# Experts' second choices finish the output rows: two tile phases in place of a combining stage

## What was changed

Rows are kept by rank of the choice. A token's best expert gets a row with three things: x1 plus the shared expert's output (`0:D`), an id and a probability, and the normed row (`best_rows`, 516 floats wide). Its second expert gets the normed row, the token's number and a probability (`second_rows`, 260 floats). The id in the best row is the place of the token's second row. Two experts share a region, one growing from its start and the other from its end. The tiles of best experts come first: their result times the probability plus the sum beside the row is scattered to `sums`, at the place of the second row. The tiles of second experts then load the row and the sum, and scatter finished rows to the output. There is no third stage. Each half has 80 tiles, so there are 80 pairs in all. Rings for rows and results are 8 pairs deep (4 before).

Around this, in the first stage: the shared expert's gate and up products are made transposed (weights stationary, 512 tokens moving), which takes the transposes of `inner` away; the low part of `inner` is made on GpSimd; the softmax is worked out per block by tanh; VectorE operations on two tiles of 256 columns become one. The empty rows of DRAM are filled near the start and not after the count. The down product of the experts takes three float32r passes with split weights (one float32 matmul before), which needs the down weights split (`wd_hi`, `wd_lo`) before the second stage and the low part of its operand made on VectorE (`inner_rest`). The table has 22 steps (13 before). The core of the diff:

```diff
     J = S // P
-    NT = T // P
-    TILES = TOP * NT + E
-    PAIRS = TILES // 2
     REGION = T + P
-    ROW = D + 4
+    ROWS = E // 2 * REGION
+    HALF = 2 * (-(-(T // P + E - 1) // 8) * 4)
+    PAIRS = HALF
+    TILES = 2 * PAIRS
     GU = KC * 2 * F
     NOWHERE = 2 ** 30
     W = 16
-    assert D == KC * P and F == P and D == 2 * F and TOP * NT % 2 == 0 and E == B and E % 2 == 0 and TILES <= 2 * P and GU == 2 * D
-    rows = nc.dram_tensor("expert_rows", (E * REGION + P, ROW), F32, kind="Internal").ap()
-    results = nc.dram_tensor("expert_results", (TOP * T, D), F32, kind="Internal").ap()
+    SLOTS = 4
+    RING = 8
+    META0, H2, META1, ROW = D, D + 4, 2 * D + 4, 2 * D + 8
+    assert D == KC * P and F == P and D == 2 * F and E == B and E % 2 == 0 and GU == 2 * D and B == 16
...
+    best_rows = nc.dram_tensor("best_rows", (ROWS, META1), F32, kind="Internal").ap()
+    second_rows = nc.dram_tensor("second_rows", (ROWS, ROW - H2), F32, kind="Internal").ap()
+    sums = nc.dram_tensor("sums", (ROWS, D), F32, kind="Internal").ap()
     x_blocks = x.rearrange("b (j p) d -> p b j d", p=P)
-    out_blocks = out.rearrange("b (j p) d -> p b j d", p=P)
-    result_blocks = results.rearrange("(k b j p) d -> p k b j d", k=TOP, b=B, p=P)
+    out_rows = out.rearrange("b s d -> (b s) d")
...
+            def fill(rows, at, end, semaphore):
+                regions = rows.rearrange("(g r) d -> r g d", r=REGION)
+                nowhere = fill_rows[:, None, at:end].to_broadcast([P, E // 2, end - at])
+                sp.dma_start(regions[0:P], nowhere).then_inc(semaphore, W)
+                sp.dma_start(regions[REGION - P:REGION], nowhere).then_inc(semaphore, W)
+            wait_apart(sp, const_ready, 1)
+            fill(second_rows, H2, ROW, filled)
+            fill(best_rows, 0, META1, filled)
             wait_apart(sp, attn_lo, 3)
             wait_apart(sp, ffn_lo, 3)
...
-            sp.dma_start(rows[E * REGION:E * REGION + P, :], fill_rows[:]).then_inc(filled, W)
-            wait_apart(sp, fill_ready, 1)
-            regs = [sp.alloc_register(f"row_reg{m}") for m in range(4)]
-            with sp.Fori(0, E // 4) as e:
-                sp.load(regs, fill_at[0:1, bass.ds(4 * e, 4)])
-                for at in [sp.snap(r, min_val=0, max_val=E * REGION) for r in regs]:
-                    sp.dma_start(rows[bass.ds(at, P), :], fill_rows[:]).then_inc(filled, W)
-            wait_apart(sp, filled, W * (E + 1))
-            for p in range(2):
-                wait_apart(sp, sent1[p], W * J * B // 2)
-                wait_apart(sp, sent2[p], W * J * B // 2)
-            wait_apart(sp, tab_ready, 1)
-            regs += [sp.alloc_register(f"row_reg{m}") for m in range(4, 8)]
...
-            for w in range(4):
-                wait_apart(sp, by_sent[w], W * 2 * PAIRS // 4)
-            wait_apart(sp, tab_ready, 1)
-            def load_results(b, w, n):
-                if known(n, 1):
-                    wait_apart(sp, both_added, J * b - 3 * J)
-                for k in range(TOP):
-                    sp.dma_start(res[:, w, k], result_blocks[:, k, b, :, :]).then_inc(res_in[w], W)
-            for w in range(4):
-                load_results(w, w, 0)
-            with sp.Fori(1, B // 4) as i:
...
+            def load_best(q, r, at):
+                for h in range(2):
+                    sp.dma_start(ring[:, 2 * r + h, 0:META1], best_rows[bass.ds(at[h], P), :]).then_inc(rows_in[r], W)
+            def load_second(q, r, at):
+                for h in range(2):
+                    sp.dma_start(ring[:, 2 * r + h, H2:ROW], second_rows[bass.ds(at[h], P), :]).then_inc(rows_in[r], W)
+            def load_sums(q, r, at):
+                for h in range(2):
+                    sp.dma_start(ring[:, 2 * r + h, 0:D], sums[bass.ds(at[h], P), :]).then_inc(sums_in[r], W)
+            for i in range(2):
+                at = starts_of(8 * i)
+                for m in range(4):
...
+            for g in range(2):
+                at = starts_of(P + 8 * g)
+                for m in range(4):
+                    wait_apart(sp, by_sent[4 * g + m], 2 * W * n)
+                    load_second(8 * n + 4 * g + m, 4 * g + m, at[2 * m:2 * m + 2])
+            for g in range(2):
+                at = starts_of(P + 8 * g)
+                for m in range(4):
+                    load_sums(8 * n + 4 * g + m, 4 * g + m, at[2 * m:2 * m + 2])
+            with sp.Fori(n + 1, 2 * n) as i:
+                for g in range(2):
+                    at = starts_of(16 * i + 8 * g - 16 * n + P)
+                    for m in range(4):
+                        wait_apart(sp, by_sent[4 * g + m], 2 * W * i)
+                        load_second(8 * i + 4 * g + m, 4 * g + m, at[2 * m:2 * m + 2])
+                        load_sums(8 * i + 4 * g + m, 4 * g + m, at[2 * m:2 * m + 2])
+            for r in range(RING):
+                wait_apart(sp, by_sent[r], 2 * W * 2 * n)
...
             def shared_down_of(k, j):
-                pe.wait_ge(innerT_ready, J * k + j + 1)
-                if known(k, 1) or j:
-                    pe.wait_ge(shared_added, J * k + j)
-                three_passes(dn[:, 0:D], lambda a, c: innerT[a][:, j % 2, c * P:(c + 1) * P],
+                if j == 0:
+                    pe.wait_ge(innerT_ready, 2 * k + 2)
+                at = (j % 2) * D
+                three_passes(shared_out[j // 2][:, at:at + D], lambda a, c: innerT[a][:, c, j * P:(j + 1) * P],
                              lambda b, c: wshd[b][:, c, :]).then_inc(dn_done, 1)
-            def inner_transposes(k, j):
-                pe.wait_ge(inner_ready, J * k + j + 1)
-                if j:
-                    pe.wait_ge(innerT_ready, J * k + j)
-                transposes(cb, 0, [inner[:, j % 2, c * P:(c + 1) * P] for c in range(KC)], th_done)
...
-                def shared_gate_up(j):
-                    if known(k, 1) or j >= 2:
-                        pe.wait_ge(inner_ready, J * k + j - 1)
-                    three_passes(shared_bank[j % 2][:], lambda a, c: h2T[a][:, c, j * P:(j + 1) * P],
-                                 lambda b, c: wsh[b][:, c, :]).then_inc(gu_done, 1)
+                def shared_gate(c):
+                    if c:
+                        pe.wait_ge(silu_ready, 2 * k + 1)
+                    elif known(k, 1):
+                        pe.wait_ge(shared_added, 2 * k)
+                    three_passes(gu[:], lambda a, i: wsh[a][:, i, c * P:(c + 1) * P],
+                                 lambda b, i: h2T[b][:, i, :]).then_inc(gate_done, 1)
+                def shared_up(c):
+                    if c:
+                        pe.wait_ge(inner_ready, 2 * k + 1)
+                    elif known(k, 1):
+                        pe.wait_ge(shared_added, 2 * k - 1)
+                    three_passes(dn[:], lambda a, i: wsh[a][:, i, D + c * P:D + (c + 1) * P],
+                                 lambda b, i: h2T[b][:, i, :]).then_inc(up_done, 1)
...
-                                     down_w_flat[:, bass.ds(at[h], D)], start=True, stop=True)
+                    last = three_passes(bdn[p][:, h * D:(h + 1) * D], lambda a, c: b_innerT[a][:, p, h * P:(h + 1) * P],
+                                        lambda b, c: down_parts[b][:, bass.ds(at[h], D)], depth=1)
                 last.then_inc(bdn_done, 1)
...
+            def inner_hi(k, c):
+                act.wait_ge(inner_ready, 2 * k + c + 1)
+                if known(k, 1):
+                    act.wait_ge(dn_done, J * k)
+                act.activation(innerT[0][:, c, :], inner[:, c, :], ACT.Copy).then_inc(innerT_hi, 1)
...
+                def gated_inner(c):
+                    dve.wait_ge(silu_ready, 2 * k + c + 1)
+                    dve.wait_ge(up_done, 2 * k + c + 1)
+                    if known(k, 1):
+                        dve.wait_ge(innerT_ready, 2 * k + c - 1)
+                    dve.tensor_tensor(inner[:, c, :], dn[:], act_s[:, c, :], ALU.mult).then_inc(inner_ready, 1)
+                def add_shared(g):
+                    dve.wait_ge(dn_done, J * (k - 1) + 2 * g + 2)
+                    two = ring[:, J * mt + 2 * g:J * mt + 2 * g + 2, 0:D]
+                    dve.tensor_tensor(two, two, shared_out[g][:].rearrange("q (j d) -> q j d", j=2),
+                                      ALU.add).then_inc(shared_added, 1)
...
+            dve.wait_ge(count_done, 2)
+            rows_of = misc[0:1, :].rearrange("q (a k t) -> q a k t", a=2, k=TOP)
+            dve.tensor_copy(starts[:], misc[0:1, 0:TOP * P]).then_inc(tab_ready, 1)
+            dve.tensor_copy(weights_at[:].rearrange("q (k t) -> q k t", k=TOP), rows_of[:, 1, :, 0:HALF]).then_inc(tab_ready, 1)
             for e in range(0, E - POOL_SPLITS, 2):
-                if e == 2:
-                    dve.wait_ge(count_done, 2)
-                    dve.tensor_copy(table[:], misc[0:1, :]).then_inc(tab_ready, 1)
                 dve.wait_ge(w_hi_ready, e // 2 + 1)
```

(112 more changed lines are left out.)

948 lines of the change are left out of this document (462 added, 486 removed).

## The computation

```python
a = tanh(xn @ WA.T); b = xn @ WB.T; g = sigmoid(xn @ Wg.T + bg); dx = xn @ WD.T + bD
h_t = a_t * h_{t-1} + b_t                       # along the 512 tokens
x1 = x + (h @ WC.T) * g + dx * (1 - g)
h2 = layernorm(x1)
shared = (silu(h2 @ shared_gate) * (h2 @ shared_up)) @ shared_down
probs = softmax(h2 @ router); topk_probs, topk_idx = top_k(probs, 2)
routed = sum over the two chosen e: prob_e * ((silu(h2 @ gate_e) * (h2 @ up_e)) @ down_e)
out = x1 + routed + shared
```

## The kernel as it stood

| what | value |
|---|---|
| time, median of 3 (range) | 781.3 us (778.25 to 783.77) |
| profiled execution: its own time | 781.42 us |
| profiled execution: span | 779.4 us |
| busy TensorE (PE) / VectorE (DVE) | 607.3 us (78%) / 541.3 us (69%) |
| busy ScalarE (ACT) / GpSimd (POOL) | 322.0 us (41%) / 370.4 us (48%) |
| DMA | 96.90 MB, mean 124 GB/s |

### One profiled run, no edit

One profiled execution on the slowest core, in us unless ns is written; L12 is line 12 of the kernel. 1 busy time (PEld: TensorE's weight loads), 2 busy tenths in 40 slices (PEclk: granted clock), 3 DMA queues, 4 the chain that ended last, 5 costly groups with the idle time before them and its releaser, 6 DMA issues.

```text
span 779.4 us, 16372 instructions
## 1 busy us (share of the span) xinstructions
PE 607.3 (78%) x3740; PEld 503.0 (65%) x3741; DVE 541.3 (69%) x1660; ACT 322.0 (41%) x733; POOL 370.4 (48%) x516
## 2 busy tenths in 40 slices
PE   3699999999999999999975787987888898860000
PEld 2477777777787777777763686886777787750000
DVE  8878889988889888888837554444444454455776
ACT  4366554556555565555452333333333333330000
POOL 3215445565445565445466365655555555661000
PEclk9889999999999999999985799999999999995555
DMA  4894111111110111111125245444344344417998
GB/s 154 275 309 147 42 50 36 49 55 48 41 48 34 48 55 48 41 48 42 43 102 168 79 148 153 129 137 154 121 146 145 122 151 127 153 35 238 379 385 291
DMA packets 82805, 96.90 MB, mean 124 GB/s; under 512 B 10142, under 2 KB 74066, under 8 KB 82774
## 3 DMA queue, kind: packets, MB, share of 16 engines
q1 hardware_dynamic: 61270, 54.32, 22.9%
q0 software_dynamic: 13056, 33.84, 12.0%
q10 hardware_dynamic: 8448, 8.39, 3.1%
HBM read 52.04 MB, written 46.57 MB: 127 GB/s over the span
## 4 chain that ended last, share of the span: by engine, by line
PE 56%; issue 12%; DVE 10%; DMA 5%; ACT 4%; another core or an unknown queue 3%; SPq 1%; DVEq 1%; POOL 1%; POOLq 0%; ACTq 0%
PE gd L601 12%; PE gu L405 6%; PE tr L398 5%; PE tr L405 5%; PE gd L436 5%; DMA raw_w<-expert_results 5%; PE dn L405 4%; PE misc L527 4%; PE dn L618 4%; PE gu L618 3%; PE cb L398 3%; PE misc L405 2%; DVE tokens L1288 1%; DVE w_lo L1225 1%
## 5 line engine op out<-in xcount | busy, mean ns | idle before, releaser
L1350 POOL DMA_INDIRECT expert_rows<-row_buf,slot x128 | 127.4, 995 | 140.9 <-DVE slot L1007 102.5
L1418 POOL DMA_INDIRECT expert_results<-raw_w,row_ids x144 | 141.7, 984 | 79.1 <-issue 39.5
L601 PE MATMUL gd<-w_hi,bx 128*128 x576 | 112.6, 298 | 4.0 <-DVE bx L1231 4.0
L436 PE MATMUL gd<-wgd,xT 128*128 128x512 f32 x384 | 101.8, 401 | 5.2 <-DVE xT L932 5.2
L1250 DVE TENSOR_TENSOR raw_w<-gd,raw_w 128x256 f32<-128x256 f32 x72 | 30.5, 424 | 94.0 <-ACT raw_w L822 52.6
L601 PEld LDWEIGHTS gd<-w_hi,bx 128*128 128x128 f32 x576 | 85.7, 193 | 8.2 <-issue 4.4
L436 PEld LDWEIGHTS gd<-wgd,xT 128*128 128x128 f32 x384 | 71.2, 195 | 19.3 <-DVE xT L932 3.6
L398 PE MATMUL tr<-ident,row_buf 128*128 128x128 f32 x416 | 64.7, 279 | 14.5 <-issue 7.2
L816 ACT ACTIVATE bx<-tr 128x512 fp32r<-128x512 f32 x71 | 42.4, 598 | 77.1 <-PE tr L398 49.9
L1231 DVE TENSOR_TENSOR bx<-tr,bx 128x512 fp32r<-128x512 f32 x72 | 49.6, 689 | 31.7 <-ACT bx L816 19.6
L398 PEld LDWEIGHTS tr<-ident,row_buf 128*128 128x128 f32 x416 | 50.5, 143 | 28.7 <-issue 17.6
(11 more groups left out here) (158 smaller groups left out, 1273.4 us busy)
## 6 DMA issues: line engine op xcount, KB each, us to landing
row_buf<-expert_rows SPq DMA_DIRECT2D x144, 130.0 KB
raw_w<-expert_results SPq DMA_DIRECT2D x32, 512.0 KB, 11.0
tokens<-in_x SPq DMA_DIRECT2D x16, 512.0 KB, 5.0
out<-tokens ACTq DMA_DIRECT2D x16, 512.0 KB, 7.2
expert_results<-raw_w,row_ids POOLq DMA_INDIRECT x144
expert_rows<-fill_rows SPq DMA_DIRECT2D x17, 130.0 KB
raw_w<-in_gate_w SPq DMA_DIRECT2D x16, 128.0 KB
raw_w<-in_up_w SPq DMA_DIRECT2D x16, 128.0 KB
```

Of the source, the lines that this page charges most:

```text
L436: pe.matmul(gd[j % 2][:], xT[a][:, c, j * P:(j + 1) * P], wgd[b][:, c, :], start=(a, b, c) == (0, 0, 0), stop=False)
L601: last = pe.matmul(bgu[p][:, h * 2 * F:(h + 1) * 2 * F], bx[a][:, p, (h * KC + c) * P:(h * KC + c + 1) * P], gate_up_w[b][:, bass.ds(at[h] ...
L1350: pool.indirect_dma_start(out=rows, out_offset=bass.IndirectOffsetOnAxis(ap=slot[:, q, choice, j:j + 1], axis=0), in_=row_buf[:, q, j, :], ...
L1418: pool.indirect_dma_start(out=results, out_offset=bass.IndirectOffsetOnAxis(ap=row_ids[:, at, h:h + 1], axis=0), in_=y[:, w, h, :], in_off ...
```

## A guess before measuring

Three stages in series, each with its own limit: TensorE nearly always busy in the first, busy 205 of 240 us in the second, DMA engines full in the last. 781 - 70 - 16 + 10 + 24 + 5 = 734 us, 80% range 708 to 768.

## Timing with the edit

Change in run time: +3.4%.

The changed kernel takes 810.6 us (median of 10 runs, 803.5 to 812.4). The kernel before, run beside it on the same chip, takes 781.9 us (10 runs). The ratio is 1.0345, with a 95% interval of 1.0304 to 1.0387; the two medians alone would give 1.037. The profiled execution of the changed kernel took 806.56 us by its own time and has a span of 804.8 us.

A forecast was written before the change was run, and what follows sets the result against it.

The forecast's parts named there:

- The last stage, -70 us: Third stage, from TensorE's stop at about 700 us to the end at 779: all goes except last scatters, estimated 8 us.
- The first stage, -16 us: First stage: four pairs of transposes a block go, GpSimd gains two subtractions; -1 us a block taken, -16 us.
- Between the stages, +10 us: Between first and second stage: VectorE does one more gate/up weight split and four for down weights before the first product.
- The pairs, +24 us: Second stage: at 3.65 us a pair, 80 pairs take 292 us against 268, VectorE staying under TensorE's pace.
- 5 for the first sums: Second stage, where second-choice tiles wait for the first sums: 5 us added.
- The way to the slower side: VectorE's and GpSimd's longer sequences and larger traffic set 4.3 us a pair, first stage gains nothing: about 802 us; slower 0.05.

## Afterwards

### Why the forecast of 734 us was wrong

The forecast was 734 us; the changed kernel took 810.6 us and the kernel before 781.9. The 68.5 us of the last stage were won as forecast. They were eaten up by eight more pairs (29 us, foreseen), a border between the stages that is 12 us longer (10 were foreseen), a first stage 21 us longer where 16 less were forecast, and pairs slower by 0.39 us each (31 us, not foreseen).

The main cause of the loss is in the first stage: the low part of `inner`, the shared expert's product of gate and up (128x512 float32), is subtracted on GpSimd twice a block. With this subtraction cut to 8 of its 512 columns, and all else of the change kept, the kernel took 789.1 us on a chip on which the changed kernel took 817.2 and the kernel before 781.5. So this one operation costs 28 of the 36 us that the change lost there. In the trace of the result itself it is less: the first stage ended at 440.5 us, and at 420.4 with the subtraction cut, 20 us. The slower pairs weigh as much, but what makes them slower is shown only in part.

**The last stage, -70 us: right.** From the last pair's gate and up product to the end it was 85.8 us and is 17.3, 68.5 less.

**The first stage, -16 us: wrong, it took 21 us more.** The step that failed is "GpSimd gains two subtractions a block and its longer queue may hold up the additions. I take -1 us a block". It priced the removed transposes by their place on the chain and left the new subtraction as a remark with no price. A block went from 23.4 to 25.2 us; with the subtraction at 8 columns it took 24.0. The subtraction takes 1.33 us, and the shared down product waits for it. While it runs, a VectorE operation of 128x8 can take 1.26 us in place of 0.17: in the changed kernel one line of them took 426 ns in the mean, with the narrow subtraction 165, and VectorE's busy time fell by 22.5 us over the span. Which of the two ways costs more isn't measured. The Trainium skill, page "SBUF — State Buffer", section "Who interferes with whom", says that a VectorE instruction with two SBUF inputs contends with a GpSimd instruction that reads SBUF. The trace agrees: the slowed operation on `newton_t` and `half_var` has two SBUF inputs, 1.26 us beside 0.17. That sentence doesn't cover a `tensor_scalar` of 128x8 with one SBUF input, which went from 161 to 563 ns as well. The same section of the Trainium skill says that a `tensor_scalar` can enter a mode with two ports and can then contend with GpSimd as well; no run here shows whether this one did.

The other half of that step, the 16 us to be won from the removed transposes, failed as well. Even with the subtraction cut, the first stage ended at 420.4 us, where the kernel before needs 419.1, though the transposes of `inner` were gone. TensorE was busy 169 us of 190 then, and 181 before: work left it and no time was gained. What sets the pace of the block there no run tells.

**Between the stages, +10 us: near in size (12), by luck, since the wait was another one.** The forecast had VectorE's ten weight splits on the path, at the price that four of them have in the kernel before, 10 us. There they run beside three splits on GpSimd:

```profile
419.72 9.76 POOL L1402 TENSOR_TENSOR w_lo<-raw_w,w_hi 128x1024 fp32r<-128x1024 f32 x3 [3.10 <-DVE tokens L938]
...
421.55 10.14 DVE L1225 TENSOR_TENSOR w_lo<-raw_w,w_hi 128x1024 fp32r<-128x1024 f32 x4
```

That is 2.5 us for each on VectorE. In the changed kernel GpSimd had none to do at that time, and VectorE's ten took 11.5 us together, 1.15 each. What the end hung on was the last scatter of the first stage, which held GpSimd 12.02 us beside these splits, where the scatter before it took 0.96; the rows of the first pairs were loaded only behind it. With the splits held back until the scatter had landed, it took 0.96 us, and the border 22.5 us for 25.4 to 27.1, since the first product then waited for the splits.

**The pairs, +24 us (and 5 for the first sums): took 61 more.** The eight more pairs were counted rightly: at the old 3.63 us they are 29 us. The old pairs had been taken at 268 us from a count of matmuls and took 261, so the forecast's own pace meant +31 and not +24. VectorE waited once for the first sums, 4.4 us. The step that failed is the pace: "With 3.65 us a pair", from TensorE's matmul counts and VectorE "still under that pace". A pair took 4.02 us, 0.39 more than before, which is 31 us over 80 pairs. Neither engine's work is the reason: the down product took 0.72 us as forecast, VectorE was busy 2.2 us a pair, and without late signals a pair takes 3.28 us (3.19 before). Of the 31 us, 24 are more late time and 7 the rest. TensorE's signals came more than 1 us after the recorded end of the product in 25 of 80 pairs, 59 us in all; before, in 16 of 72 pairs, 31 us. With one of a pair's two GpSimd scatters left out in the second half, that half had no late signal in 40 pairs and took 3.35 us a pair; the unchanged first half of the same run took 4.07, and the second half of the changed kernel 4.07 and 4.15 in its two traces. With half the bytes of the best rows and none of the sums loaded, a pair took 4.03 us; with the loads of two pairs issued together 3.94; with the scatters one transpose later there were only 18 late signals, and a pair still took 3.98. The down product in one pass gave 3.92. (Five traces with unchanged code for the pairs gave 4.02 to 4.15.) So the second scatter is shown to be worth 0.7 us of a pair's pace. But the kernel before has two scatters a pair too, at 3.63. Why they cost more in the changed kernel is not settled. The three passes may have a share of about 0.1 us, and TensorE's granted clock was at its lower level for 47 us of the pairs, 8 before.

**The way to the slower side** named 4.3 us a pair and no gain in the first stage, 802 us. Its direction was right in both parts; it had 4.3 for 4.02 and did not have the 21 us lost in the first stage. The 5% given to it was too little: the first stage had been taken at its gain, and what the new subtraction does to its neighbours was not one of the terms.

### What to carry to other kernels

An operation moved to GpSimd because GpSimd has room is to be priced twice: by its own time on the chain, and by what it does to the small VectorE operations beside it (here 28 us for 32 subtractions of 1.3 us). A scatter issued by GpSimd is to be kept out of a run of wide VectorE operations when something waits for its landing. A VectorE operation's price is to be read where GpSimd does not run beside it, or with it: the same weight split took 2.5 us and 1.15. Where a pair's pace is read from counts of matmuls, the time from a product's end to its reader's start belongs in the sum: the late signals alone made it 0.44 us a pair before the change and 0.74 after.

### What the runs showed of the hardware that was not expected

- An indirect DMA issued by GpSimd took 12.02 us instead of 0.96 while VectorE subtracted float32 tiles of 128x1024 with both inputs in SBUF, and 0.96 again when VectorE waited for it.
- TensorE's signals reached the other engines up to 3.3 us after the recorded end of the products, several at once, in 22 of 25 cases within 1 us of the end of a pair's second GpSimd scatter (17 of 25 in the changed kernel's other trace, 8 of 16 in the kernel before). With one scatter a pair there were 0 of these in 40 pairs, with two 15 of 40. The profile puts this time under "another core or an unknown queue", on a kernel with one core. The reader starts late too, so it isn't the record alone. Whether the signal or the product is late isn't shown, as the ends of products are modelled.
- GpSimd's subtraction of 128x512 stretched a VectorE operation of 128x8 from 0.17 to 1.26 us; both ended together.
- A float32 subtraction of 128x1024 on VectorE took 2.5 us beside the same operation on GpSimd (there 3.3 us each), and 1.15 us without it.
- The same two programs differ between chips by more than their runs on one: the changed kernel was 1.0345 and 1.0498 of the kernel before, with intervals that don't meet. It took 810.6 us on one chip and 817.2 on the other, the kernel before 781.9 and 781.5.
